# An attention graph kernel on one core: its first two blocks of each layer select 36 and 24 of 62 columns on TensorE, in place of 18

## The chip, the cores and the metric

The kernel runs on one core of one Trainium2 chip. The metric is the time of one execution on the device in microseconds, given as the median of several runs. The engines are called PE (TensorE), DVE (VectorE), ACT (ScalarE), POOL (GpSimd) and SP (SyncE, which here only issues transfers).

## What is computed

A graph with 12500 nodes and 412500 edges goes through one edge network and three graph attention layers. Edges are sorted by their target node. One attention layer is:

```python
h = (x @ W.T).reshape(n, heads, ch)
a_s = (h * att_s[None]).sum(-1)
a_d = (h * att_d[None]).sum(-1)
logits = jax.nn.leaky_relu(a_s[src] + a_d[dst], neg_slope)
m = jax.ops.segment_max(logits, dst, num_segments=n)
ex = jnp.exp(logits - m[dst])
denom = jax.ops.segment_sum(ex, dst, num_segments=n)
alpha = ex / (denom[dst] + 1e-16)
out = jax.ops.segment_sum(alpha[:, :, None] * h[src], dst, num_segments=n)
```

The costly part is h[src]: for each of the 412500 edges one row of 32 features of its source node is needed, with its score a_s. The edge network ahead of the layers needs x[src] in the same way.

## The kernel before

**Tiling.** The edges lie on 128 partitions with 3224 columns each, cut into NB = 52 blocks of CB = 62 columns. The three attention layers each run over the 52 blocks, in ROUNDS = 26 rounds of two; blocks alternate between two buffers (k = 0, 1), which are the two halves of the tile ringg (slotg[k], 62 rows of ROW = 36 values per partition).

**Two ways to fetch a row.** The first PG = 44 columns of a block are gathered by POOL (gather, L753; each column is one indirect DMA, L764, from table_d in HBM, with source indices that SP loads into index). The last KG = 18 columns are selected by PE: a node number is split into a position on 128 partitions and a column of 98, of which seven are told apart (C2 = 7) by a matmul with a one-hot, and the other 14 (C1 = 14) by a mask on DVE. Columns are selected two at a time, a pair; a block has KP = 9 pairs. The table stands in SBUF as parts, two pieces of each value.

- ACT (turn, L1150) makes a pair's one-hot: seven Square activations of the source keys against a constant (L1160, tile apart, a ring of three) and one Relu (L1166, tile onehot_t, a ring of two). Keys of a block are broadcast to all partitions by SP (load_keys, L625, from keys_d into keyb[k]). After four pairs of a block (AHEAD1, L1170) it stops for the exp of the block before (exps, L1148), and then makes the other five.
- PE (fetch_block, L990) does 28 matmuls for a pair (L1001) into one of three PSUM buffers (RS = 3, L67), when the one-hot is there and DVE has read the pair three before.
- DVE (columns, L1639) multiplies the product by the mask onehot_c1 (L1648, made for a block by c1_of, L1635) and sums over 14 (L1652) into the block's buffer. scores (L1658) then makes the attention score of the 18 selected columns (L1663, L1668); gathered rows bring theirs with them.

**The order on DVE.** window (L1739) takes one block k: the mask for block + 2, then blockg (L1685) with pairs of the next block between its steps: pair 0, then the wait for the block's gathers, logits (L1705), softmax inputs for ACT (L1715), the running sums of the target scores for the next block (spread_ad, L1675, which waits for adb), pair 1, the weights (L1726), and 34 scans (L1731) with a pair after each five. After the scans the block's sum is given to SP, which stores it to scan_d (one_round, L674). Pair 8 and the scores of the next block end the window.

**The order on POOL.** At a layer's start POOL scatters the 98 columns of the target scores (L768 into ad_d), fetches one row of adn_d, and gathers block 0 and block 1. From round 1 on it waits before each block for its indices (s_ind) and for the store of the same buffer two blocks ago (s_st), and gathers 44 columns. After block 51 it waits for the last stores and fetches the 98 node rows from scan_d, of which the next layer's table is made.

**The order on SP.** Indices, flags and keys of blocks 0 and 1 are loaded as the layer before ends. Then come the table stores, the row of ad_d, the loads of adb, and the rounds: wait for the keys' last reader (s_ohb), load keys of block + 2, wait for the block's gathers, load indices of block + 2, wait for the block's sum, store it, load flags and adb of block + 2.

The table is made quarter by quarter as the node rows arrive. PE may select as soon as parts is written, while POOL is still to scatter.

## Time and profile before

| | us |
|---|---|
| median of 3 runs | 13237.85 |
| lowest, highest | 13237.3, 13259.96 |
| the profiled execution, whole | 13233.13 |
| its span | 13231.4 |
| POOL busy | 9892.4 (75%) |
| PE busy | 11460.5 (87%) |
| ACT busy | 8848.7 (67%) |
| DVE busy | 7430.2 (56%) |

The span is that of the profiled execution, and 1.7 us lie around it. Busy is time in which an instruction of the engine runs. Issuing a transfer and waiting are not busy. The edge network takes the first 3640 us, and the three attention layers about 3150 us each.

### The profile page before, as it was taken

The numbers are of one execution on the slowest core, as the hardware profiler recorded it, in microseconds if no ns is written. First come the engines' busy times: TensorE is split into PE (matmuls) and PEld (weight loads), VectorE is DVE, ScalarE is ACT, GpSimd is POOL, SyncE is SP. The second block draws the span as 40 slices with busy tenths as digits, with TensorE's granted clock in tenths as the row PEclk, the third lists the DMA queues.
The fourth block names the chain that finished last, engine by engine and source line by source line (L and its number), as shares of the span: only waits on it lengthen the run. The fifth ranks groups of instructions, "written<-read, shape, count | busy, mean of one in ns | idle before, by whom it ended". The sixth has DMA issues, their size and how long they took to land.

```text
span 13231.4 us, 185135 instructions
## 1 busy us (share of the span) xinstructions
PE 11460.5 (87%) x58489; PEld 10130.9 (77%) x58489; DVE 7430.2 (56%) x16114; ACT 8848.7 (67%) x15866; POOL 9892.4 (75%) x10436
## 2 busy tenths in 40 slices
PE   2899999999929999999946999999982999999994
PEld 2677777777728888888846888888882888888883
DVE  3455555555526666666644666666662666666664
ACT  0567777677627777777735777777772777777773
POOL 6777777777677777777777777777777777777776
PEclk9999999999969999999978999999996999999997
DMA  7233333333212222222211222222211222222221
GB/s 229 61 68 70 66 74 66 69 66 74 57 23 50 49 49 49 49 49 49 49 39 30 49 49 49 49 49 49 49 45 24 50 49 49 49 49 49 49 49 34
DMA packets 977477, 736.85 MB, mean 56 GB/s; under 512 B 700545, under 2 KB 915169, under 8 KB 956259
## 3 DMA queue, kind: packets, MB, share of 16 engines
q1 hardware_dynamic: 590305, 496.50, 13.4%
q0 software_dynamic: 331488, 181.76, 9.6%
q10 hardware_dynamic: 55456, 56.30, 1.3%
q14 instruction: 176, 1.44, 0.0%
q8 instruction: 52, 0.85, 0.0%
HBM read 430.33 MB, written 303.39 MB: 55 GB/s over the span
## 4 chain that ended last, share of the span: by engine, by line
POOL 36%; PE 32%; issue 17%; ACT 6%; DMA 4%; DVE 3%; ACTq 0%; POOLq 0%; DVEq 0%; SPq 0%
POOL ringg L764 29%; PE psum L1001 15%; PE psum L891 11%; POOL nd_all L764 3%; PE psum L923 3%; DMA scan_d<-ringg 2%; POOL ad_d L768 2%; PE psum L934 2%; ACT apart L1057 2%; ACT apart L1160 2%; DMA ringg<-table_d,index 1%; ACT xt_sb L1076 1%; PE psum L912 1%; ACT onehot_t L1166 1%; DVE ringg L1731 1%
## 5 line engine op out<-in xcount | busy, mean ns | idle before, releaser
L1001 PE MATMUL psum<-parts,onehot_t 128*128 128x448 f32 x39312 | 8203.5, 371 | 683.6 <-ACT onehot_t L1166 515.6
L1001 PEld LDWEIGHTS psum<-parts,onehot_t 128*128 128x128 f32 x39312 | 7535.8, 192 | 1350.9 <-ACT onehot_t L1166 573.0
L764 POOL DMA_INDIRECT ringg<-table_d,index x6864 | 6484.7, 945 | 2091.7 <-issue 2085.0
L1160 ACT ACTIVATE apart<-keyb,iota_key 128x256 bf16<-128x256 f16 x9828 | 4055.7, 494 | 0.0
L1166 ACT ACTIVATE onehot_t<-apart,onesn 128x1792 fp32r<-128x1792 bf16 x1404 | 2520.0, 1795 | 1038.3 <-PE psum L1001 1024.5
L764 POOL DMA_INDIRECT ring<-in_x,index x2600 | 2484.7, 956 | 803.9 <-issue 774.2
L1648 DVE TENSOR_TENSOR xt_sb<-psum,h_sb 128x896 f32<-128x896 f32 x1404 | 1518.1, 1081 | 1596.6 <-PE psum L1001 1576.5
L891 PE MATMUL psum<-parts,onehot_t 128*128 128x448 f32 x8736 | 1912.8, 370 | 51.6 <-DVE parts L1423 51.6
L891 PEld LDWEIGHTS psum<-parts,onehot_t 128*128 128x128 f32 x8736 | 1598.1, 189 | 172.2 <-issue 60.9
L1652 DVE TENSOR_REDUCE ringg<-xt_sb 128x64 f32<-128x896 f32 x1404 | 1525.1, 1086 | 47.8
L1731 DVE TENSOR_TENSOR_SCAN ringg<-psum,sumc,ringg 128x62 f32<-128x62 f32 x5304 | 1371.3, 327 | 5.5
L1438 DVE TENSOR_TENSOR picked<-psum,ringg 128x448 f32<-128x448 f32 x624 | 389.9, 625 | 1394.6 <-PE psum L891 1382.9
L1076 ACT ACTIVATE xt_sb<-psum 96x512 f32<-96x512 f32 x832 | 486.6, 585 | 806.6 <-PE psum L912 792.7
L1148 ACT ACTIVATE psum<-ex_in 128x248 f32<-128x248 f32 x156 | 59.6, 382 | 1403.4 <-DVE ex_in L1715 1403.4
L1705 DVE TENSOR_TENSOR lg<-ringg,adb 128x124 f32<-128x124 f32 x156 | 58.7, 376 | 1646.6 <-DMA ringg<-table_d,index 1646.6
L1057 ACT ACTIVATE apart<-keyb,iota_key 128x256 bf16<-128x256 f16 x2184 | 903.2, 498 | 108.0 <-DMA keyb<-keys_d 108.0
L934 PEld LDWEIGHTS psum<-w_sb,h_sb 128*128 128x128 f32 x3328 | 437.6, 190 | 301.5 <-issue 202.4
L923 PE MATMUL psum<-xt_sb,w_sb 96*64 96x256 f32 x3328 | 542.7, 405 | 120.6 <-ACT xt_sb L1076 120.6
L1454 DVE TENSOR_TENSOR_SCAN ring<-same,fillc,ringg 128x62 f32<-128x62 f32 x1664 | 581.7, 350 | 90.3 <-DMA same<-flags_d 40.8
L1062 ACT ACTIVATE onehot_t<-apart,onesn 128x1792 fp32r<-128x1792 bf16 x312 | 559.0, 1792 | 61.4 <-PE psum L891 50.4
L912 PE MATMUL psum<-ident,ring 128*96 128x128 f32 x3328 | 499.6, 273 | 55.5 <-DVE ring L1454 54.6
L934 PE MATMUL psum<-w_sb,h_sb 128*128 128x64 f32 x3328 | 542.3, 285 | 0.0
(228 smaller groups left out, 4556.6 us busy)
## 6 DMA issues: line engine op xcount, KB each, us to landing
scan_d<-ringg SPq DMA_DIRECT2D x156, 1116.0 KB
ringg<-table_d,index POOLq DMA_INDIRECT x6864
keyb<-keys_d SPq DMA_DIRECT2D x156, 576.0 KB, 5.8
xd_d<-ringg ACTq DMA_DIRECT2D x1, 51584.0 KB, 169.4
ringg<-xd_d SPq DMA_DIRECT2D x52, 992.0 KB
scan_d<-nd_all SPq DMA_DIRECT2D x52, 992.0 KB, 4.6
ring<-in_edge_attr SPq DMA_DIRECT2D x49, 992.0 KB
ring<-in_x,index POOLq DMA_INDIRECT x2600
```

Of the source, the lines that this page charges most:

```text
L764: pool.indirect_dma_start(out=rows, out_offset=None, in_=table, in_offset=bass.IndirectOffsetOnAxis(ap=index, axis=0)).then_inc(signal, 16)
L891: last = pe.matmul(sel0_ps[t % 2], onehot_t[:, (k * KP0 + t // 2) % RT, c, t % 2 * P:(t % 2 + 1) * P], parts0[:, part, c * C1 * D:(c + 1) ...
L912: last = pe.transpose(t_ps[i % 2][0:3 * D, q * P:(q + 1) * P], slot0[k][:, GW * i + j, :], ident[:, :])
L923: last = pe.matmul(h_ps[g % 2][h * HID:(h + 1) * HID, 0:2 * P], w1_sb[:, :], xt_sb[0:3 * D, g % 2, 2 * h * P:2 * (h + 1) * P], start=True, ...
L934: last = pe.matmul(v_ps[m % 2][:, j:j + 2, :], h_sb[:, g % 2, q * P:(q + 1) * P], w2_sb[:, :], start=True, stop=True)
L1001: last = pe.matmul(sel_ps[i % RS][:, t, :], onehot_t[:, (k0 + i) % RT, c, t * P:(t + 1) * P], parts[:, part, c * C1 * FG:(c + 1) * C1 * FG ...
L1057: last = act.activation(apart[:, (k * KP0 + q) % RE, c, :], keys, ACT.Square, bias=iota_key[:, c:c + 1])
L1160: last = act.activation(apart[:, i % RE, c, :], keys, ACT.Square, bias=iota_key[:, c:c + 1])
L1166: act.activation(onehot_t[:, (k0 + i) % RT, :, :], apart[:, i % RE, :, :], ACT.Relu, scale=-1.0, bias=onesn[:, 0:1]).then_inc(s_ohc, 1)
L1648: tt(picked, prod, onehot_c1[:, k, 2 * i:2 * i + 2, :].unsqueeze(2).broadcast_to([P, 2, FG, C1]), ALU.mult).then_inc(s_pick, 1)
L1652: dve.reduce_sum(rows[:, :, 1:HW - 1], picked.rearrange("p a (h k) c -> p (a h) k c", h=2), X).then_inc(s_row, 1)
L1731: last = dve.tensor_tensor_scan(rows[:, :, c], ex[:, 0, h, 0:n], rows[:, :, c], sumc[:, c:c + 1], ALU.mult, ALU.add)
```

## The change

For block 0 of each attention layer, PE selects 18 more columns (9 pairs, XP[0]) and POOL gathers 26; for block 1, PE selects 6 more (3 pairs, XP[1]) and POOL gathers 38. All other blocks stay as they are. The keys of these columns (26 to 43, of which block 1 uses the last six) form two key sets of their own, numbers 52 and 53 (NB and NB + 1), after the 52 of the blocks; they are made in the setup with the others, so that 972 columns of keys are made for 936.

The pairs come in the order: block 0's added nine, block 0's own nine, block 1's added three, block 1's own nine, then as before. The added set of block 0 is loaded into key buffer 0, block 0's own set into buffer 1. SP loads the added set of block 1 into buffer 0 when ACT has made nine pairs, ahead of its wait for the scatters, and block 1's own into buffer 1 when ACT has made 18, behind the loads of adb. DVE takes all 18 pairs of block 0 and their scores before spread_ad, and the three added ones of block 1 in the first window, before its pair 0 and the wait for block 0's gathers. The waits that count gathers, pairs, masks and key loads are shifted to match. The parts of the diff that only size tensors by the new number of keys are left out here.

```diff
@@ -66,7 +66,13 @@
-    assert NB * KP % 6 == 0 and 2 * KP % 6 == 0
+    XP = (KP, 3)
+    XC = (2 * XP[0], 2 * XP[1])
+    PAIRS = NB * KP + XP[0] + XP[1]
+    SETS = NB + 2
+    KEYS = SETS * KG
+    assert PAIRS % 6 == 0 and 2 * KP % 6 == 0 and (2 * KP + sum(XP)) % 6 == 0 and all(p % 3 == 0 for p in (KP, *XP))
+    assert PG >= 2 * KG
     def before_reuse(i, n0, ring):
...
@@ -643,12 +649,12 @@
-                        sp.wait_ge(s_g[l - 1][k], 16 * PG * ROUNDS)
+                        sp.wait_ge(s_g[l - 1][k], 16 * (PG * ROUNDS - XC[k]))
...
-                        sp.wait_ge(s_ohb, l * NB * KP)
-                    load_keys(k, k)
+                        sp.wait_ge(s_ohb, l * PAIRS)
+                    load_keys(NB if k == 0 else 0, k)
...
@@ -656,6 +662,9 @@
+                first = l * PAIRS
+                sp.wait_ge(s_ohb, first + XP[0])
+                load_keys(NB + 1, 0)
...
@@ -663,13 +672,13 @@
+                sp.wait_ge(s_ohb, first + XP[0] + KP)
+                load_keys(1, 1)
...
                 def store_sum(k, j0, n, blocks):
...
-                first = l * NB * KP
                 def one_round(k, j0, gathered, blocks, n1, keys=None, compared=None):
...
@@ -687,10 +696,10 @@
                 with sp.Fori(0, ROUNDS - 1) as r:
...
-                        one_round(k, r * (2 * CB) + k * CB, (r + 1) * (16 * PG), r * 2 + (done + k + 1), CB,
-                                  r * 2 + (k + 2), r * (2 * KP) + (first + (k + 1) * KP))
+                        one_round(k, r * (2 * CB) + k * CB, r * (16 * PG) + 16 * (PG - XC[k]), r * 2 + (done + k + 1), CB,
+                                  r * 2 + (k + 2), r * (2 * KP) + (first + sum(XP) + (k + 1) * KP))
...
-                    one_round(k, (NB - 2 + k) * CB, ROUNDS * 16 * PG, done + NB - 1 + k, 0)
+                    one_round(k, (NB - 2 + k) * CB, 16 * (ROUNDS * PG - XC[k]), done + NB - 1 + k, 0)
...
@@ -832,7 +841,7 @@
-                    gather(table_d, k, PG, lambda j: slotg[k][:, j, :], s_g[l][k])
+                    gather(table_d, k, PG - XC[k], lambda j: slotg[k][:, j, :], s_g[l][k])
                 with pool.Fori(1, ROUNDS) as r:
...
@@ -987,10 +996,10 @@
-            def fetch_block(n0, k0):
...
-                for i in range(KP):
+            def fetch_block(n0, k0, pairs=KP):
...
+                for i in range(pairs):
...
@@ -1008,13 +1017,15 @@
-                first = l * NB * KP
...
-                fetch_block(first, 0)
-                fetch_block(first + KP, KP)
+                n0 = l * PAIRS
+                for k in range(2):
+                    for pairs in (XP[k], KP):
+                        fetch_block(n0, n0 - l * PAIRS, pairs)
+                        n0 += pairs
                 with pe.Fori(1, ROUNDS) as r:
...
-                        fetch_block(r * (2 * KP) + (first + k * KP), k * KP)
+                        fetch_block(r * (2 * KP) + (n0 - 2 * KP + k * KP), k * KP)
...
@@ -1147,15 +1158,15 @@
-                def turn(n0, k, k0, pairs, use):
+                def turn(n0, k, k0, pairs, use, skip=0):
...
-                            act.wait_ge(s_keyb[k], use + l * (16 * ROUNDS))
+                            act.wait_ge(s_keyb[k], use + l * (16 * (ROUNDS + 1)))
...
-                        keys = keyb[:, k, 2 * i:2 * i + 2, :].rearrange("q i p -> q (i p)")
+                        keys = keyb[:, k, 2 * (skip + i):2 * (skip + i) + 2, :].rearrange("q i p -> q (i p)")
...
@@ -1166,23 +1177,26 @@
-                first = l * NB * KP
+                first = l * PAIRS
...
-                turn(first, 0, 0, range(KP), 16)
+                turn(first, 0, 0, range(XP[0]), 16)
+                turn(first + XP[0], 1, XP[0], range(KP), 16)
+                turn(first + XP[0] + KP, 0, XP[0] + KP, range(XP[1]), 32, KP - XP[1])
+                first += sum(XP)
...
-                    turn(first + (b + 1) * KP, k1, k1 * KP, range(AHEAD1), ((b + 1) // 2 + 1) * 16)
+                    turn(first + (b + 1) * KP, k1, k1 * KP, range(AHEAD1), ((b + 1) // 2 + 2) * 16)
...
                 with act.Fori(1, ROUNDS - 1) as r:
...
-                        turn(n1, 1 - k, (1 - k) * KP, range(AHEAD1), (r + (k + 1)) * 16)
+                        turn(n1, 1 - k, (1 - k) * KP, range(AHEAD1), (r + (k + 2)) * 16)
...
-                turn(first + (NB - 1) * KP, 1, KP, range(AHEAD1), ROUNDS * 16)
+                turn(first + (NB - 1) * KP, 1, KP, range(AHEAD1), (ROUNDS + 1) * 16)
...
@@ -1393,7 +1407,9 @@
-            link(dve.tensor_copy(flat[0].rearrange("p (b j) -> p b j", j=KG), src_v))
+            early_v = src_i[:, 0:2 * CB].rearrange("p (b j) -> p b j", j=CB)[:, :, PG - KG:PG]
+            mark(dve.tensor_copy(flat[0][:, 0:NB * KG].rearrange("p (b j) -> p b j", j=KG), src_v))
+            link(dve.tensor_copy(flat[0][:, NB * KG:KEYS].rearrange("p (b j) -> p b j", j=KG), early_v))
...
@@ -1623,20 +1639,20 @@
-                first = l * NB * KP
+                first = l * PAIRS
                 def one_block(v, b):
...
-                def c1_of(b, m):
+                def c1_of(b, m, order=None):
...
-                    dve.wait_ge(s_keys, b + (l * NB + 1))
...
-                def columns(n0, k, wanted):
+                    dve.wait_ge(s_keys, l * SETS + order if order else b + (l * SETS + 3))
...
+                def columns(n0, k, wanted, m=None, at=0):
...
@@ -1645,32 +1661,34 @@
-                        tt(picked, prod, onehot_c1[:, k, 2 * i:2 * i + 2, :].unsqueeze(2).broadcast_to([P, 2, FG, C1]),
+                        own = 2 * i if at == 0 else KG + at + 2 * i
+                        tt(picked, prod, onehot_c1[:, k if m is None else m, own:own + 2, :].unsqueeze(2).broadcast_to([P, 2, FG, C1]),
...
-                        rows = slotg[k][:, PG + 2 * i:PG + 2 * i + 2, :].rearrange("p a (h k) -> p (a h) k", h=2)
+                        rows = slotg[k][:, PG + at + 2 * i:PG + at + 2 * i + 2, :].rearrange("p a (h k) -> p (a h) k", h=2)
...
-                def scores(blocks, k, selected):
+                def scores(blocks, k, selected, p0=PG):
...
-                    rows = slotg[k][:, PG:CB, :].rearrange("p j (h k) -> p j h k", h=2)[:, :, :, 1:HW - 1]
-                    tt(scored.rearrange("p j (h k) -> p j h k", h=2), rows,
-                       att_ps.rearrange("p (h k) -> p h k", h=2).unsqueeze(1).broadcast_to([P, KG, 2, FK]),
+                    made = scored[:, 0:CB - p0, :]
+                    rows = slotg[k][:, p0:CB, :].rearrange("p j (h k) -> p j h k", h=2)[:, :, :, 1:HW - 1]
+                    tt(made.rearrange("p j (h k) -> p j h k", h=2), rows,
+                       att_ps.rearrange("p (h k) -> p h k", h=2).unsqueeze(1).broadcast_to([P, CB - p0, 2, FK]),
...
-                        dve.reduce_sum(slotg[k][:, PG:CB, HW - 1:ROW:HW], scored.rearrange("p j (h k) -> p j h k", h=2),
+                        dve.reduce_sum(slotg[k][:, p0:CB, HW - 1:ROW:HW], made.rearrange("p j (h k) -> p j h k", h=2),
...
-                        dve.reduce_sum(slotg[k][:, PG:CB, HW - 1], scored, X).then_inc(s_score, 1)
+                        dve.reduce_sum(slotg[k][:, p0:CB, HW - 1], made, X).then_inc(s_score, 1)
...
-                        dve.tensor_copy(slotg[k][:, PG:CB, ROW - 1], slotg[k][:, PG:CB, HW - 1]).then_inc(s_score, 1)
+                        dve.tensor_copy(slotg[k][:, p0:CB, ROW - 1], slotg[k][:, p0:CB, HW - 1]).then_inc(s_score, 1)
                 def spread_ad(k, n, use, blocks, first=False):
...
@@ -1738,24 +1756,31 @@
                 def window(r, k, ahead=True):
-                    n1 = r * (2 * KP) + (first + (k + 1) * KP)
-                    if ahead:
+                    n1 = r * (2 * KP) + (first + sum(XP) + (k + 1) * KP)
+                    early = isinstance(r, int) and r + k == 0
+                    if ahead and not early:
...
-                    dve.memset(slotg[1 - k][:, PG:CB, 0:ROW:HW], 1.0)
-                    blockg(k, CB, (r + 1) * (16 * PG), r * 2 + (done + k), r * 2 + (done + k + 1),
+                    dve.memset(slotg[1 - k][:, PG - XC[1] if early else PG:CB, 0:ROW:HW], 1.0)
+                    if early:
+                        columns(first + XP[0] + KP, 1, range(XP[1]), 0, -XC[1])
+                        c1_of(2, 0)
+                    blockg(k, CB, r * (16 * PG) + 16 * (PG - XC[k]), r * 2 + (done + k), r * 2 + (done + k + 1),
...
-                    scores(r * 2 + (done + k + 1), 1 - k, n1 + KP)
...
-                c1_of(0, 0)
-                c1_of(1, 1)
+                    scores(r * 2 + (done + k + 1), 1 - k, n1 + KP, PG - XC[1] if early else PG)
...
+                c1_of(NB, 0, 1)
+                c1_of(0, 1, 2)
...
-                dve.memset(slotg[0][:, PG:CB, 0:ROW:HW], 1.0)
-                columns(first, 0, range(KP))
-                scores(done, 0, first + KP)
+                dve.memset(slotg[0][:, PG - XC[0]:CB, 0:ROW:HW], 1.0)
+                columns(first, 0, range(XP[0]), 0, -XC[0])
+                c1_of(NB + 1, 0, 3)
+                columns(first + XP[0], 0, range(KP), 1)
+                c1_of(1, 1, 4)
+                scores(done, 0, first + XP[0] + KP, PG - XC[0])
...
```

## Rows read from the trace of the kernel before

**Rows 1.** The page: totals, released chain, two ACT and SP groups.

```profile
PE 11460.5 (87%) x58489; PEld 10130.9 (77%) x58489; DVE 7430.2 (56%) x16114; ACT 8848.7 (67%) x15866; POOL 9892.4 (75%) x10436
...
POOL 36%; PE 32%; issue 17%; ACT 6%; DMA 4%; DVE 3%; ACTq 0%; POOLq 0%; DVEq 0%; SPq 0%
...
L1160 ACT ACTIVATE apart<-keyb,iota_key 128x256 bf16<-128x256 f16 x9828 | 4055.7, 494 | 0.0
...
keyb<-keys_d SPq DMA_DIRECT2D x156, 576.0 KB, 5.8
```

**Rows 2.** Groups by line, first layer, 3912 to 6771: count, busy, mean, idle.

```profile
L1001 PE MATMUL psum<-parts,onehot_t 128*128 128x448 f32 x12768 | 2663.4, 371 | 215.3 <-ACT onehot_t L1166 173.0 <-DVE xt_sb L1648 42.3
...
L764 POOL DMA_INDIRECT ringg<-table_d,index x2288 | 2162.1, 945 | 697.3 <-issue 695.7 <-DMA scan_d<-ringg 1.5
```

**Rows 3.** Timeline of POOL: start, duration (us), then idle before. Block starts.

```profile
3912.44 0.96 POOL L764 DMA_INDIRECT ringg<-table_d,index  x1 [0.30 <-issue]
...
3967.38 0.95 POOL L764 DMA_INDIRECT ringg<-table_d,index  x1 [0.30 <-issue]
...
4022.37 0.94 POOL L764 DMA_INDIRECT ringg<-table_d,index  x1 [0.30 <-issue]
...
6770.55 0.94 POOL L764 DMA_INDIRECT ringg<-table_d,index  x1 [0.30 <-issue]
...
7059.21 0.96 POOL L764 DMA_INDIRECT ringg<-table_d,index  x1 [0.31 <-issue]
```

**Rows 4.** Busy per stretch: length, PE, PEld, DVE, ACT, POOL, granted clock, DMA.

```profile
3806.00:3815.00 9.00, 8.35 (x33) 7.60 (x33) 1.39 (x5) 0.55 (x1) 6.87 (x8) 0.75 0.02 1
3815.00:3877.00 62.00, 61.64 (x305) 56.80 (x303) 20.50 (x20) 48.42 (x82) 47.07 (x50) 1.00 0.02 2
4085.00:4140.00 55.00, 52.79 (x252) 48.49 (x252) 35.04 (x70) 41.87 (x74) 41.59 (x45) 0.97 0.21 50
```

**Rows 5.** Timeline of PE: bursts of selection matmuls, first and second layer.

```profile
3806.65 69.99 PE L1001 MATMUL psum<-parts,onehot_t 128*128 128x448 f32 x336 [12.87 <-DVEq L1754]
3918.94 7.85 PE L1001 MATMUL psum<-parts,onehot_t 128*128 128x448 f32 x28 [42.30 <-DVE xt_sb L1648]
3975.82 4.47 PE L1001 MATMUL psum<-parts,onehot_t 128*128 128x448 f32 x11 [49.02 <-ACT onehot_t L1166]
...
6952.17 70.71 PE L1001 MATMUL psum<-parts,onehot_t 128*128 128x448 f32 x336 [12.83 <-DVEq L1754]
```

**Rows 6.** Timeline of DVE: setup, first pairs, scores, adb, logits.

```profile
251.56 1.13 DVE L1399 SCALAR_TENSOR_TENSOR dst_f<-dst_f 128x936 f32<-128x936 f32 x1
...
3814.39 1.09 DVE L1648 TENSOR_TENSOR xt_sb<-psum,h_sb 128x896 f32<-128x896 f32 x1 [7.43 <-PE psum L1001]
...
3859.69 1.09 DVE L1648 TENSOR_TENSOR xt_sb<-psum,h_sb 128x896 f32<-128x896 f32 x1 [3.45 <-PE psum L1001]
...
3862.72 0.75 DVE L1668 TENSOR_REDUCE ringg<-nd_all 128x36 f32<-128x576 f32 x1
3916.82 0.47 DVE L1680 TENSOR_TENSOR_SCAN adb<-flagb,adb 128x62 f32<-128x62 f32 x2 [53.34 <-DMA adb<-ad_d]
...
3968.42 0.37 DVE L1705 TENSOR_TENSOR lg<-ringg,adb 128x124 f32<-128x124 f32 x1 [48.50 <-DMA ringg<-table_d,index]
```

**Rows 7.** Timeline of ACT: the one-hot of the third pair.

```profile
3814.45 1.79 ACT L1166 ACTIVATE onehot_t<-apart,onesn 128x1792 fp32r<-128x1792 bf16 x1 [9.29 <-PE psum L1001]
```

**Rows 8.** Issues of SP: a key load and the store of block 0.

```profile
3916.25 0.35 SPq L627 DMA_DIRECT2D keyb<-keys_d  x1
...
4004.87 0.37 SPq L670 DMA_DIRECT2D scan_d<-ringg  x1
```

**Rows 9.** The chain in order of time: a settled block's store.

```profile
4169.15 4.10 DMA scan_d<-ringg
```

**Rows 10.** Timeline of DVE, then of POOL, before the first layer.

```profile
3687.11 1.09 DVE L1547 TENSOR_TENSOR ring<-nd_all,b_sb 128x896 f32<-128x896 f32 x1 [38.72 <-DMA nd_all<-scan_d,end_i]
...
3687.33 1.69 POOL L764 DMA_INDIRECT nd_all<-scan_d,end_i  x1 [0.30 <-issue]
```

More of the change, by code:

```diff
@@ L106, in gnn_program @@
     flags_d = nc.dram_tensor("flags_d", (2, EP), F32, kind="Internal").ap()
-    keys_d = nc.dram_tensor("keys_d", (NB * KG, P), F16, kind="Internal").ap()
+    keys_d = nc.dram_tensor("keys_d", (KEYS, P), F16, kind="Internal").ap()
     dst_d = nc.dram_tensor("dst_d", (P, W * W), F32, kind="Internal").ap()
@@ L133, in gnn_program @@
         assert RE * 2 * C2 * P * 2 <= COLS * 4
-        KT = -(-NB * KG // P)
+        KT = -(-KEYS // P)
         keys_t = sb("keys_t", [P, KT, P], F16)
-        c1s = sb("c1s", [P, NB, KG], F16)
+        c1s = sb("c1s", [P, SETS, KG], F16)
         iota_key = sb("iota_key", [P, C2])
@@ L291, in gnn_program @@
         att_ps = psum[:, 512:512 + D]
-        scored = nd_all[:, 0:KG * D].rearrange("p (j f) -> p j f", f=D)
+        scored = nd_all[:, 0:2 * KG * D].rearrange("p (j f) -> p j f", f=D)
         h_ps = [psum[:, (2 + k) * 512:(3 + k) * 512] for k in range(2)]
@@ L436, in gnn_program @@
         s_out = sem("s_out")
-        flat = [dst_f[:, i * NB * KG:(i + 1) * NB * KG] for i in range(3)]
+        flat = [dst_f[:, i * KEYS:(i + 1) * KEYS] for i in range(3)]
         block = ctx.enter_context(nc.Block())
@@ L552, in _ @@
             sp.wait_ge(s_keyt, KT)
-            whole = NB * KG // P
+            whole = KEYS // P
             sp.dma_start(keys_d[0:whole * P, :].rearrange("(m q) p -> q m p", q=P),
                          keys_t[:, 0:whole, :]).then_inc(s_keyd, 16)
-            sp.dma_start(keys_d[whole * P:NB * KG, :], keys_t[0:NB * KG - whole * P, whole, :]).then_inc(s_keyd, 16)
+            sp.dma_start(keys_d[whole * P:KEYS, :], keys_t[0:KEYS - whole * P, whole, :]).then_inc(s_keyd, 16)
             sp.wait_ge(s_srcd, 16)
@@ L877, in _ @@
             for m in range(KT):
-                n = min(P, NB * KG - m * P)
+                n = min(P, KEYS - m * P)
                 pe.transpose(t_ps[m // 4][0:n, m % 4 * P:(m % 4 + 1) * P], flat[2][:, m * P:m * P + n],
@@ L1403, in _ @@
             for m in range(KT):
-                n = min(P, NB * KG - m * P)
+                n = min(P, KEYS - m * P)
                 dve.tensor_copy(keys_t[0:n, m, :], t_ps[m // 4][0:n, m % 4 * P:(m % 4 + 1) * P]).then_inc(s_keyt, 1)
@@ L1765, in _ @@
                 window(ROUNDS - 1, 0, ahead=False)
-                blockg(1, CB, ROUNDS * 16 * PG, done + NB - 1, done + NB)
+                blockg(1, CB, 16 * (ROUNDS * PG - XC[1]), done + NB - 1, done + NB)
                 dve.tensor_copy(mrep[:, :].rearrange("p (h k) -> p h k", h=2),
```

## The prediction

> **What bounds the kernel now.** I read the totals and the released chain first [rows 1], then the groups of one attention layer's gather stretch [rows 2], then the POOL instructions one by one [rows 3]. In the totals PE looks like the bound (87% busy against 75% for POOL), and that misleads. POOL's idle time is nearly all called "issue": it stands between two gathers and waits for nobody. In the first layer 2288 gathers hold POOL busy for 2162.1 us and idle for 697.3 us, of which 695.7 us is issue [rows 2]. The starts of the first and the last gather give the true price: (6770.55 - 3912.44) / 2287 = 1.250 us per gather [rows 3], which is 55.0 us for a block of 44. Block boundaries fall at 3912.44, 3967.38 and 4022.37, 55 apart each time, so POOL never waits for a buffer. PE in the same stretch still has 215.3 us of idle time, most of it behind ACT [rows 2], and by the code ACT stands there before the exp of a block, whose input waits for that block's gathers. The layer's pace is POOL's.
>
> The released chain also names PE and the store of scan_d [rows 1]. But all of POOL's waits for scan_d in the layer's 2288 gathers come to 1.5 us [rows 2]: where the chain steps from a store to a gather it names the latest signal, not a wait that cost anything.
>
> At a layer's start the picture is different. POOL still scatters 98 columns of ad_d until 3912, while PE has its operand from 3806.65 on [rows 5]. PE selects 12 pairs (9 of block 0, 3 of block 1) in 69.99 us, and is then out of buffers: up to 3975.82 it does one pair more and idles for 42.30 + 49.02 = 91.3 us [rows 5].
>
> **The change part by part.** Pairs are counted below in the order in which the new code takes them: 0 to 8 are block 0's added ones, 9 to 17 its own, 18 to 20 block 1's added ones, 21 to 29 its own.
>
> *Removed:* block 0 gathers 26 columns for 44, block 1 gathers 38 for 44. That is 24 gathers per layer, 24 x 1.250 = 30.0 us, 90.0 us in three layers. As POOL runs from the first scatter to the last gather without a wait, every later gather of the layer starts earlier by the gathers gone ahead of it, if POOL still finds nothing to wait for.
>
> *Added on PE and ACT:* 12 pairs per layer. DVE takes pairs at 3814.39 and, eight later, at 3859.69 [rows 6], so one costs 5.66 us, and 12 cost 68 us. They fit into PE's 91.3 us of idle time. What counts is the deadline, and I work it out in the first layer's times. Block 0's gathers end 18 x 1.250 = 22.5 us earlier, so its logits, now at 3968.42 [rows 6], can start at 3945.9. Before that DVE must have taken pair 21. With the cadence kept, pair 17 is ready at 3814.39 + 17 x 5.66 = 3910.6. Its product and sum and the scores over 36 columns (at most twice the 0.75 us of 18, two operations [rows 6]) end at 3915.9, before the adb load lets DVE go on at 3916.8 [rows 6]. Pair 21 is ready at 3933.3 and taken by 3935.5. That is 10.4 us ahead of the gathers. In the second layer PE starts 107.0 us ahead of the first gather (6952.17 to 7059.21), against 105.8 us here [rows 3, 5]: the same picture, and the first layer is the tighter one.
>
> *The next deadline* is the store that frees slot 0 for block 2. From logits to store issue took 36.5 us in block 0 (3968.42 to 4004.87), with a slow pair on PE after its idle time [rows 6, 8]. So the store is issued at 3982.4 at the latest and lands 4.1 us later, as a settled one does [rows 9], at 3986.5. POOL ends block 1's gathers at 3912.44 + 64 x 1.250 = 3992.4. The margin shrinks from 13.4 us (4009.0 to 4022.37) to 5.9 us, but it stays. Block 1's own pairs are done at about 3981.6 (PE now goes on 7.4 us after the logits, at 3975.82, so then at 3953.3, and does five pairs of 5.66 us), its scores at 3986, its gathers at 3993: no wait. Its store comes near 4030, with the next user of the slot at 4047.4. From there PE needs 9 x 5.66 = 51 us for each block's 55 and falls back into the old rhythm, where it is busy for 52.8 us of 55 [rows 4].
>
> *Moved or added waits on SP.* The load of block 1's added keys waits for the keys of ACT's ninth pair, made by 3814.45 + 6 x 5.66 = 3848 [rows 7], and what stands behind it on SP waits for the scatters' end at 3912 anyway, so it holds nobody. Block 1's own keys are loaded behind the adb loads, where a key load goes out at 3916.25 today [rows 8]; it lands after 5.8 us [rows 1], at 3922.1. ACT writes the one-hot of pair 2 at 3814.45 and so that of pair 20 at 3814.45 + 18 x 5.66 = 3916.3, and begins pair 21's keys 1.8 us later, at 3918.1 [rows 7]. It then waits 4 us, and 2.9 us (4055.7 us over 1404 pairs [rows 1]) + 1.8 us of work later the one-hot is ready at 3926.8, while PE is free for it at 3927.6. Cost: nothing, and even 10 us more would stay under the gathers. Queued behind this load on SP is only the first round, whose next act is due at 3945.
>
> *Added on DVE:* 12 products and sums of 2.2 us and two small comparisons per layer, in the stretch in which it idles now; cost zero on the path. In the setup 972 key columns stand for 936: 4% on 12 operations of at most 1.13 us [rows 6], and one small copy, so 0 to 0.7 us; I take 0. The two comparisons read two SBUF operands. In an earlier stretch such a DVE operation (3687.11, 1.09 us) stands over a gather of 1.69 us [rows 10], where one takes 0.95 [rows 3]. I bound this at 0 to 0.9 us a layer and take 0.
>
> The sum: the profiled execution took 13233.13 us (span 13231.4). 13233.13 - 90.0 = 13143.2. The median of the runs lies 4.7 us above it, so I predict 13148 us for the median, 0.68% faster. A change below 0.2% (26 us) could not be told from none here.
>
> **The rivals.**
>
> *A margin is used up (partial gain).* If block 0's store lands late, POOL waits before block 2, once per layer, and each us beyond 5.9 costs 3 us in all. For 5 to 15 us of lateness past the margin: 13163 to 13193. For it: two margins shrink. Against it: every link has a row of its own.
>
> *The added DVE work holds POOL back.* 12 x 2.17 = 26 us per layer of the 30 would go, leaving 12 us: 13226, within 0.2%. The row of the 1.69 us gather speaks for some such effect. Against it: block 0's 44 gathers, with DVE almost idle, take 54.94 us, and block 1's, with DVE working through nine pairs, 54.99 us [rows 3]. So this work costs POOL nothing.
> The Trainium skill ("SBUF — State Buffer", "Who interferes with whom") states that a DVE instruction with two SBUF inputs contends with a GpSimd instruction that reads SBUF. By that rule only the two added comparisons could cost POOL time, at most 0.9 us a layer, and the sum would be 13148 to 13151 us. By that rule, the trace agrees in the one long gather, and it shows nothing of it in the pairs, whose product reads PSUM.
>
> *PE is late and nothing is gained.* If the first 22 pairs cost 7.9 us each, as one pair after long idle does now (7.85 us) [rows 5], pair 21 is taken 36 us after the logits' new time; less the margin of 5.9, POOL waits 30 us, and the time stays near 13238.
>
> *Slower.* The same place, PE at the lower of its two clock levels (1.2 GHz in place of 2.4) through the whole opening burst. A pair would cost 11.3 us, twice 5.66; pair 21 is ready near 3806.65 + 22 x 11.3 = 4055, 112 us late including DVE; POOL waits 106 us and has saved 30: 76 us per layer, 13238 + 228 = 13466 us. The old kernel, which needs 13 pairs by 3968, would not feel this. It decides from 7.9 us per pair up. Against it: the granted clock is 0.75 in the first 9 us and 1.00 in the 62 us after them, and 0.97 in a settled block [rows 4]; the change fills the idle time after which the pair was slow.
>
> **How the numbers follow.** Full gain 0.82; a margin used up 0.08; DVE against POOL 0.03; PE late, nothing gained 0.04; slower 0.03. The first case's own span is 13143 to 13151 with the unknown costs (0.9 x 3 and 0.7 us above, and the 4.7 us between profile and median below), and a few us for a median of three runs. Reaching into the partial gain I set 13139 to 13172. Faster by over 0.2%: 0.91; within 0.2%: 0.06; slower by over 0.2%: 0.03.
>
> **What would show it.** Right: 2264 gathers per layer at 1.250 us with no wait but issue; the first burst of PE some 20 pairs or more without a gap; logits of block 0 near 3945.9 when the layer's first gather is at 3912.4; the store at about 3982; the layer's length down by 30 us each time. Wrong: a POOL row with an idle time behind the store of scan_d at block 2; DVE's logits behind PE and not behind the gather; gathers above 1.25 us in the opening; a granted clock below 1 in the burst. If the layers shrink by less than 29 us, the first such row says where.

## The result, and the profile after

| | before | after |
|---|---|---|
| median of the runs compared | 13237.58 us (4 runs, 13236.29 to 13259.96) | 13151.74 us (4 runs, 13148.8 to 13154.34) |
| the profiled execution, whole (its span) | 13233.13 (13231.4) | 13151.13 (13149.4) |

The kernel after takes 0.9934 of the time of the one before, interval [0.9921, 0.9946]: 85.8 us less. I had predicted 13148 us, which is 3.7 us below what came.

The first lines are from the page of the profile after: busy time and instructions of each engine, the released chain by engine, then groups of instructions (count, busy us, mean ns, idle before) and the key loads. They answer to [rows 1].

```profile
PE 11640.9 (89%) x59497; PEld 10302.0 (78%) x59497; DVE 7517.4 (57%) x16193; ACT 9011.6 (69%) x16154; POOL 9827.8 (75%) x10364
...
POOL 34%; PE 34%; issue 16%; ACT 6%; DMA 4%; DVE 3%; ACTq 0%; POOLq 0%; DVEq 0%; SPq 0%
...
L1010 PE MATMUL psum<-parts,onehot_t 128*128 128x448 f32 x40320 | 8382.3, 370 | 414.1 <-ACT onehot_t L1177 375.3
...
L773 POOL DMA_INDIRECT ringg<-table_d,index x6792 | 6418.7, 945 | 2069.8 <-issue 2061.3
L1171 ACT ACTIVATE apart<-keyb,iota_key 128x256 bf16<-128x256 f16 x10080 | 4158.8, 493 | 8.6 <-DMA keyb<-keys_d 8.6
...
keyb<-keys_d SPq DMA_DIRECT2D x162, 576.0 KB
```

POOL has 72 instructions fewer (10364 for 10436), ACT 252 key tables more (10080 for 9828), PE 1008 matmuls more. POOL is 65 us less busy and PE 180 us more, and the time still falls: the totals alone would have pointed the other way.

The group of gathers of the first layer, from the groups by line in the stretch 3905 to 6776, answers to [rows 2]: 24 gathers fewer, the same mean of 945 ns, and as before 1.5 us of idle time put down to scan_d (the usual 0.30 us ahead of a gather, five times).

```profile
L773 POOL DMA_INDIRECT ringg<-table_d,index x2264 | 2140.0, 945 | 689.9 <-issue 688.4 <-DMA scan_d<-ringg 1.5
```

The timeline of POOL (start, duration, idle before) answers to [rows 3]: the first gather of block 0, of block 1 and of block 2, the last of the layer, and the first of the second layer.

```profile
3917.57 0.96 POOL L773 DMA_INDIRECT ringg<-table_d,index  x1 [0.30 <-issue]
...
3950.04 0.94 POOL L773 DMA_INDIRECT ringg<-table_d,index  x1 [0.30 <-issue]
...
3997.49 0.95 POOL L773 DMA_INDIRECT ringg<-table_d,index  x1 [0.30 <-issue]
...
6746.25 0.94 POOL L773 DMA_INDIRECT ringg<-table_d,index  x1 [0.30 <-issue]
...
7035.77 0.96 POOL L773 DMA_INDIRECT ringg<-table_d,index  x1 [0.30 <-issue]
```

Block 0 lasts 32.47 us for its 26 gathers, block 1 47.45 us for its 38. Block 2 starts with the same 0.30 us of issue as any other gather: POOL waited for no buffer. From first to last gather the layer takes 2828.68 us, where it took 2858.11. The second takes 2829.41 for 2858.50, the third 2826.62 for 2856.01, so 29.4, 29.1 and 29.4 us are gone.

PE's opening is in two views. The stretches of the first layer (length, then busy time of PE, PEld, DVE, ACT and POOL, granted clock, DMA) answer to [rows 4], and the bursts in the timeline to [rows 5].

```profile
3811.00:3820.00 9.00, 8.17 (x30) 7.40 (x31) 1.02 (x5) 0.00 (x0) 6.87 (x8) 0.69 0.02 1
3820.00:3956.00 136.00, 135.84 (x672) 125.59 (x670) 56.50 (x64) 106.50 (x185) 103.38 (x108) 1.00 0.10 20
3956.00:4113.00 157.00, 154.29 (x755) 142.93 (x756) 103.33 (x207) 123.97 (x218) 118.62 (x126) 0.99 0.23 52
4113.00:4168.00 55.00, 51.68 (x249) 47.42 (x248) 35.03 (x71) 42.22 (x75) 41.59 (x45) 0.97 0.23 49
```

```profile
3811.83 144.01 PE L1010 MATMUL psum<-parts,onehot_t 128*128 128x448 f32 x700 [12.84 <-DVEq L1776]
3958.71 154.71 PE L1010 MATMUL psum<-parts,onehot_t 128*128 128x448 f32 x756 [2.87 <-ACT onehot_t L1177]
4116.75 52.79 PE L1010 MATMUL psum<-parts,onehot_t 128*128 128x448 f32 x252 [3.32 <-ACT onehot_t L1177]
```

Where PE did 12 pairs and then stood idle for 91.3 us, it now does 25 pairs in one burst of 144 us, idles for 2.87 us behind block 0, and does 27 more. In the first 9 us the granted clock is 0.69 (0.75 before), and after them 1.00, 0.99 and 0.97, at or close to the upper level of 2.4 GHz.

DVE in the same stretch (answers to [rows 6]): first pair, pair 17, the two operations of the scores, the adb scan, pair 21, and the logits of block 0.

```profile
3819.98 1.09 DVE L1665 TENSOR_TENSOR xt_sb<-psum,h_sb 128x896 f32<-128x896 f32 x1 [7.77 <-PE psum L1010]
...
3916.24 1.09 DVE L1665 TENSOR_TENSOR xt_sb<-psum,h_sb 128x896 f32<-128x896 f32 x1 [3.45 <-PE psum L1010]
...
3918.81 1.35 DVE L1681 TENSOR_TENSOR nd_all<-ringg,psum 128x1152 f32<-128x1152 f32 x1
3920.20 1.35 DVE L1686 TENSOR_REDUCE ringg<-nd_all 128x72 f32<-128x1152 f32 x1
3922.13 0.47 DVE L1698 TENSOR_TENSOR_SCAN adb<-flagb,adb 128x62 f32<-128x62 f32 x2 [0.58 <-DMA adb<-ad_d]
...
3938.94 1.09 DVE L1665 TENSOR_TENSOR xt_sb<-psum,h_sb 128x896 f32<-128x896 f32 x1 [3.18 <-PE psum L1010]
...
3951.30 0.38 DVE L1723 TENSOR_TENSOR lg<-ringg,adb 128x124 f32<-128x124 f32 x1 [10.14 <-DMA ringg<-table_d,index]
```

ACT's first key table of pair 21, which waits for block 1's own keys:

```profile
3926.11 2.91 ACT L1171 ACTIVATE apart<-keyb,iota_key 128x256 bf16<-128x256 f16 x7 [2.36 <-DMA keyb<-keys_d]
```

SP (answers to [rows 8]): the last store of the edge network, the key load of block 1, the store of block 0, and the next load of an index.

```profile
3643.64 0.34 SPq L547 DMA_DIRECT2D scan_d<-nd_all  x1
...
3921.05 1.25 SPq L633 DMA_DIRECT2D keyb<-keys_d  x2
...
3986.87 0.37 SPq L681 DMA_DIRECT2D scan_d<-ringg  x1
...
3998.73 0.33 SPq L637 DMA_DIRECT2D index<-src_d  x1
```

### The profile page after: what moved, and what is told of

Read it like the earlier page. It is cut to its first block, busy times and chain, and to the rows that moved or that the text cites. A ratio compares the mean times of both kernels' runs of the same rounds, so it can differ in the third digit from the quotient of the medians.

```text
span 13149.4 us, 187716 instructions
## 1 busy us (share of the span) xinstructions
PE 11640.9 (89%) x59497; PEld 10302.0 (78%) x59497; DVE 7517.4 (57%) x16193; ACT 9011.6 (69%) x16154; POOL 9827.8 (75%) x10364
## 4 chain that ended last, share of the span: by engine, by line
POOL 34%; PE 34%; issue 16%; ACT 6%; DMA 4%; DVE 3%; ACTq 0%; POOLq 0%; DVEq 0%; SPq 0%
POOL ringg L773 27%; PE psum L1010 17%; PE psum L900 11%; POOL nd_all L773 3%; PE psum L932 3%; DMA scan_d<-ringg 2%; POOL ad_d L777 2%; PE psum L943 2%; ACT apart L1068 2%; ACT apart L1171 2%; DMA ringg<-table_d,index 2%; PE psum L921 1%; ACT xt_sb L1087 1%; ACT onehot_t L1177 1%; DVE ringg L1749 1%
## 5 line engine op out<-in xcount | busy, mean ns | idle before, releaser
L1010 PE MATMUL psum<-parts,onehot_t 128*128 128x448 f32 x40320 | 8382.3, 370 | 414.1 <-ACT onehot_t L1177 375.3
L1010 PEld LDWEIGHTS psum<-parts,onehot_t 128*128 128x128 f32 x40320 | 7706.1, 191 | 1089.9 <-ACT onehot_t L1177 430.4
L773 POOL DMA_INDIRECT ringg<-table_d,index x6792 | 6418.7, 945 | 2069.8 <-issue 2061.3
L1171 ACT ACTIVATE apart<-keyb,iota_key 128x256 bf16<-128x256 f16 x10080 | 4158.8, 493 | 8.6 <-DMA keyb<-keys_d 8.6
L1177 ACT ACTIVATE onehot_t<-apart,onesn 128x1792 fp32r<-128x1792 bf16 x1440 | 2584.3, 1795 | 1068.1 <-PE psum L1010 1053.9
L1665 DVE TENSOR_TENSOR xt_sb<-psum,h_sb 128x896 f32<-128x896 f32 x1440 | 1557.4, 1082 | 1716.0 <-PE psum L1010 1695.9
L900 PE MATMUL psum<-parts,onehot_t 128*128 128x448 f32 x8736 | 1914.1, 370 | 51.7 <-DVE parts L1439 51.7
L900 PEld LDWEIGHTS psum<-parts,onehot_t 128*128 128x128 f32 x8736 | 1598.8, 189 | 173.0 <-issue 61.0
L1669 DVE TENSOR_REDUCE ringg<-xt_sb 128x64 f32<-128x896 f32 x1440 | 1564.3, 1086 | 49.1
L1068 ACT ACTIVATE apart<-keyb,iota_key 128x256 bf16<-128x256 f16 x2184 | 902.8, 497 | 109.2 <-DMA keyb<-keys_d 109.2
L1073 ACT ACTIVATE onehot_t<-apart,onesn 128x1792 fp32r<-128x1792 bf16 x312 | 558.8, 1791 | 62.3 <-PE psum L900 51.3
```

The source lines that it names most:

```text
L773: pool.indirect_dma_start(out=rows, out_offset=None, in_=table, in_offset=bass.IndirectOffsetOnAxis(ap=index, axis=0)).then_inc(signal, 16)
L900: last = pe.matmul(sel0_ps[t % 2], onehot_t[:, (k * KP0 + t // 2) % RT, c, t % 2 * P:(t % 2 + 1) * P], parts0[:, part, c * C1 * D:(c + 1) ...
L1010: last = pe.matmul(sel_ps[i % RS][:, t, :], onehot_t[:, (k0 + i) % RT, c, t * P:(t + 1) * P], parts[:, part, c * C1 * FG:(c + 1) * C1 * FG ...
L1068: last = act.activation(apart[:, (k * KP0 + q) % RE, c, :], keys, ACT.Square, bias=iota_key[:, c:c + 1])
L1171: last = act.activation(apart[:, i % RE, c, :], keys, ACT.Square, bias=iota_key[:, c:c + 1])
L1177: act.activation(onehot_t[:, (k0 + i) % RT, :, :], apart[:, i % RE, :, :], ACT.Relu, scale=-1.0, bias=onesn[:, 0:1]).then_inc(s_ohc, 1)
```

## The experiments

Every kernel below was timed against the kernel before on the same chip. That one took 13236.8 us for after_again, gathers_gone, selected_too and setup_only, 13237.0 for x33, x66, x99 and dve20, and 13240.2 for the three padded ones (pad2, pad10, before_pad10). XP holds the added pairs of blocks 0 and 1.

My theory: the layer's length is POOL's count of gathers at 1.25 us each, all that is added hides, and it hides as long as block 0's store is done when POOL comes to block 2. The rivals: POOL is held back in the opening by what was added on DVE; PE's later work sets the layer's pace and a part of the gain comes from elsewhere; the margin is already used up.

**The kernel after once more** (after_again), without an edit:

> The changed kernel once more, as a yardstick for the three beside it. Both theories: 13149 to 13155 us, 83 to 88 us under the kernel before. The sum in gathers was 90 us; if the missing 4 us are a property of the kernel they stay missing, if they are scatter of single executions this median can come out at 13148.

Measured 13148.08 us (13144.25 to 13151.68), ratio 0.9932 [0.9917, 0.9947]. It is 88.7 us faster than the kernel before, a little more than the 83 to 88 expected. The first comparison's 85.8 and this 88.7 both lie just under the forecast's 90.

**The setup alone** (setup_only): the kernel before, with 972 key columns made for 936 and none of the added ones used.

```diff
+    SETS = NB + 2
+    KEYS = SETS * KG
-    flat = [dst_f[:, i * NB * KG:(i + 1) * NB * KG] for i in range(3)]
+    flat = [dst_f[:, i * KEYS:(i + 1) * KEYS] for i in range(3)]
```

> The kernel before with the larger key tables of the change (972 key columns made in the setup for 936) and nothing else; the added sets are never read. Theory A (the setup costs what its operations cost, 0 to 0.7 us): 13238 us, ratio 1.0000 to 1.0001. Theory B (the shift of about 4.5 us that the changed kernel shows at the end of the edge network comes from the larger setup): 13241 to 13243 us, ratio 1.0003 to 1.0004.

Measured 13238.57 us, ratio 1.0 [0.9991, 1.001]: 1.8 us more than before, less than the interval can tell from nothing. The setup explains no part of the gain.

**The gathers alone** (gathers_gone): the kernel before, without those 24 gathers of each layer and without any selection in their place. It leaves these columns out of the result.

```diff
+    XG = (18, 6)
-                    gather(table_d, k, PG, lambda j: slotg[k][:, j, :], s_g[l][k])
+                    gather(table_d, k, PG - XG[k], lambda j: slotg[k][:, j, :], s_g[l][k])
```

> The kernel before without the 24 gathers per layer (18 of block 0, 6 of block 1) and with no selection in their place: those columns of the two blocks keep what was in the buffer. The pure effect of the gathers. Theory A (POOL's count of gathers sets the layer's length): 72 x 1.25 = 90 us less, 13147 to 13149 us. Rival (the pace comes from the store of the buffer or from PE, as the released chain has it): clearly less than 90 us, 13165 us and more.

Measured 13146.49 us, ratio 0.9931 [0.9916, 0.9946]: 90.3 us less, for the 72 x 1.25 = 90.0 of the forecast. The interval spans about 20 us to either side, so the rows have to carry the claim: in its profile the three layers are 28.0, 29.1 and 28.9 us shorter from first to last gather, and in that of after_again, with all the selection, 28.2, 29.1 and 28.8.

**The selection alone** (selected_too): the kernel after, but POOL gathers all 44 columns of each block. The 24 that PE selects as well go into a tile that nobody reads.

```diff
-                    gather(table_d, k, PG - XC[k], lambda j: slotg[k][:, j, :], s_g[l][k])
+                    gather(table_d, k, PG, lambda j: slotg[k][:, j, :] if j < PG - XC[k] else aside[:, k, j - (PG - XC[k]), :],
+                           s_g[l][k])
```

> The changed kernel with the 24 columns selected on PE and still gathered by POOL, but into a spare tile. The pure cost of the added selection, keys and waits. Theory A (all of it lies in the time in which PE waits for POOL): equal to the kernel before within 0 to 5 us, 13237 to 13243 us. Rival (part of the added 68 us of PE work per layer, or DVE's, is on the path): 13250 us or more; if DVE's added operations held POOL back for their whole length, 13237 + 78 = 13315 us.

Measured 13236.81 us, ratio 1.0 [0.9991, 1.0009]: 0.0 us from before. What was added on PE, ACT, DVE and SP, the setup with it, costs nothing that can be told, with about 12 us to either side. Its deadlines lie 22.5 us (block 0) and 30 us (block 1) later than those of the change, so this run prices the added work and not the narrower margins; for those the rows of the change itself speak, above all the 0.30 us ahead of block 2's first gather. From the timelines of its PE and DVE: the same long burst, then 25.91 us of idle time, and DVE waiting 33.20 us for the gathers.

```profile
3807.52 143.45 PE L1013 MATMUL psum<-parts,onehot_t 128*128 128x448 f32 x700 [13.03 <-DVEq L1779]
3976.88 23.32 PE L1013 MATMUL psum<-parts,onehot_t 128*128 128x448 f32 x103 [25.91 <-ACT onehot_t L1180]
...
3969.49 0.37 DVE L1726 TENSOR_TENSOR lg<-ringg,adb 128x124 f32<-128x124 f32 x1 [33.20 <-DMA aside<-table_d,index]
```

So the parts are -90.3 for the gathers and 0.0 for the rest, -90.3 together, and the whole was measured at -85.8 and -88.7.

**Other amounts** (x33, x66, x99). The added pairs are (3, 3), (6, 6) and (9, 9) in place of (9, 3): 12, 24 and 36 gathers fewer per layer.

```diff
-    XP = (KP, 3)
+    XP = (6, 6)
-                turn(first, 0, 0, range(XP[0]), 16)
+                turn(first, 0, 0, range(XP[0]), 16, KP - XP[0])
```

> Three added pairs in block 0 and three in block 1 (12 gathers per layer in place of 24 gone, 6 added pairs in place of 12). Theory A (each gather gone is worth 1.25 us while no deadline is missed): 13236.8 - 36 x 1.25 = 13192 us. Rival (the gain comes from filling PE's idle time, or only from the earlier start of block 0, which moves by 6 gathers): 22 us less, 13214 us.

> Six added pairs in block 0 and six in block 1: the same 24 gathers and 12 pairs as the change, with block 0's logits 6 gathers (7.5 us) later and the same end of block 1's gathers. Theory A: the store of block 0 lands about 41 us after the logits, at 1.0 + 32 x 1.25 + 41 = 82 us after the first gather, where POOL is done with block 1 after 64 x 1.25 = 80 us. So POOL waits 1 to 3 us for the store at block 2 of each layer: 13150 to 13157 us, and the trace shows that wait. Rival (no such deadline): exactly the change's time and no wait.

> Nine added pairs in block 0 and nine in block 1: 36 gathers per layer gone, 18 pairs added. If only gathers count: 13236.8 - 108 x 1.25 = 13102 us. Theory A (the pairs and the store have deadlines): DVE must take pair 27 before block 0's logits, at 3814.4 + 27 x 5.66 + 2.2 = 3969.4 in the first layer's times, 23.5 us behind the gathers; pair 34, which the store needs, is ready at 4006.9, the store lands at 4014.7, and POOL, done with 52 gathers at 3977.4, waits 37 us. Of 45 us saved 8 stay: 13210 to 13218 us, slower than the change although it gathers less.

| kernel | gathers fewer in all, x 1.25 us | measured: us, less than before, [ratio's interval] | not gained, us |
|---|---|---|---|
| x33 | 36: 45 us | 13189.75, 47.2 us [0.995, 0.9978] | -2.2 |
| x66 | 72: 90 us | 13152.31, 84.7 us [0.9919, 0.9952] | 5.3 |
| x99 | 108: 135 us | 13213.7, 23.3 us [0.9973, 0.9992] | 111.7 |

Block 0's store in x66 on SP, and the first gather of block 2 on POOL:

```profile
3993.77 0.37 SPq L681 DMA_DIRECT2D scan_d<-ringg  x1
...
3999.19 0.94 POOL L773 DMA_INDIRECT ringg<-table_d,index  x1 [0.76 <-DMA scan_d<-ringg]
```

POOL's wait is 0.76 us where issue alone takes 0.30. The margin is just gone, and costs 0.46 us here, 0.75 and 0.55 us in the two later layers (idle times of 1.05 and 0.85), and not the 1 to 3 that I had expected. These 1.8 us are less than the 5.3 of the table; the rest is not more than single executions differ by. With (9, 9), PE, SP and POOL in turn:

```profile
3808.35 382.20 PE L1010 MATMUL psum<-parts,onehot_t 128*128 128x448 f32 x1876 [13.07 <-DVEq L1776]
...
4013.04 0.37 SPq L681 DMA_DIRECT2D scan_d<-ringg  x1
...
4018.41 0.94 POOL L773 DMA_INDIRECT ringg<-table_d,index  x1 [40.66 <-DMA scan_d<-ringg]
```

PE works 382 us without a gap, so late that the store goes out at 4013.04 and POOL stands for 40.4 us over its issue time. In the two later layers the same gather waits 37.73 and 36.52 us. Less 0.30 of issue each, the three waits come to 114.0 us for the 111.7 of the table. Half as many gathers again are taken away as in the change, and three quarters of the gain are lost.

**Two-operand work on DVE beside the gathers** (dve20): in the kernel after, 20 more comparisons of the kind that c1_of makes, in the first window of each layer, 9 us of them in a row.

```diff
+                        for _ in range(20):
+                            link(tt(onehot_c1[:, 0, :, :], iota_c1[:, :].unsqueeze(1).broadcast_to([P, KG, C1]),
+                               one_block(c1s, 2).unsqueeze(2).broadcast_to([P, KG, C1]), ALU.is_equal))
                         c1_of(2, 0)
```

> The changed kernel with the comparison that builds a mask done 20 times more in each layer, in the first window, where DVE waits for block 0's gathers (each reads two operands in SBUF and takes 0.41 us). It asks what DVE work with two SBUF operands costs POOL, the port rule that was the second rival. Trainium skill, SBUF — State Buffer, Who interferes with whom: such an instruction contends with a GpSimd instruction that reads SBUF; if each held POOL back for its whole length, the layers would grow by 20 x 0.41 = 8.2 us, 25 us in all. Theory A (only a few hundredths of a us per gather hit, as rows of the kernel before show beside such operations): within 1 us per layer, 13148 to 13153 us, and the gathers beside the added operations take at most 1.05 us in place of 0.94.

Measured 13149.51 us, ratio 0.9934 [0.9918, 0.9951]. The comparisons on DVE, and then the gathers on POOL in the same time:

```profile
3935.63 9.07 DVE L1769 TENSOR_TENSOR h_sb<-iota_c,c1s 128x252 f32<-128x252 f16 x20
```

```profile
3936.41 0.94 POOL L773 DMA_INDIRECT ringg<-table_d,index  x1 [0.30 <-issue]
3937.66 1.03 POOL L773 DMA_INDIRECT ringg<-table_d,index  x1 [0.30 <-issue]
3938.99 1.07 POOL L773 DMA_INDIRECT ringg<-table_d,index  x1 [0.30 <-issue]
...
3944.46 1.06 POOL L773 DMA_INDIRECT ringg<-table_d,index  x1 [0.30 <-issue]
3945.82 0.94 POOL L773 DMA_INDIRECT ringg<-table_d,index  x1 [0.30 <-issue]
```

The gather that starts 0.8 us into the comparisons still takes 0.94 us, the next six take 1.03 to 1.07 (I had expected at most 1.05), and behind them it is 0.94 again. The two later layers show the same, with 1.06 to 1.17 us for seven gathers and 1.00 to 1.07 for six. From 3936.41 to 3945.82 seven gathers take 9.41 us, where 7 x 1.250 is 8.75: 0.7 us for 9 us of such work, about 0.12 per gather touched. The change adds two comparisons of 0.45 us (9.07 / 20) per layer, which by this rate is an estimated 0.1 us per layer.

**Longer pairs** (pad2, pad10, before_pad10): dummy matmuls in each of the first 22 pairs of a layer, 4 or 20 of them, and for comparison 20 in the first 13 pairs of the kernel before.

```diff
+                        for _ in range(10 if isinstance(n0, int) and n0 + i - l * PAIRS < 22 else 0):
+                            pe.matmul(sel_ps[i % RS][:, t, :], onehot_t[:, (k0 + i) % RT, 0, t * P:(t + 1) * P],
+                                      parts[:, 0, 0:C1 * FG], start=True, stop=True)
```

> The changed kernel with the first matmul of each column of a pair done twice more (4 more per pair, 0.20 us each) in the first 22 pairs of each layer: such a pair costs 6.47 us in place of 5.66. Theory A (the deadlines of the opening): pair 28, which the store of block 0 needs, comes 12.7 us later than in the changed kernel, of which the margin of 6.6 us covers a part. POOL waits about 6 us for the store at block 2 of each layer: 13148 + 18 = 13166 us. If PE's time in the opening did not matter at all: 13148 us. If all PE time were on the path: 13148 + 3 x 17.8 = 13201 us.

> The same with 20 more matmuls per pair in the first 22 pairs: 9.7 us per pair, beyond the 7.9 us from which the prediction's slower rival decides. Theory A: pair 21 is ready at 4022 in the first layer's times and pair 28 at 4062, the store lands at 4069.5, POOL has been done since 3992.4 and waits 77 us per layer: 13148 + 231 = 13379 us, 1.1% slower than the kernel before. If the opening had more slack than the sums say, less.

> The kernel before with the same 20 more matmuls in each of its first 13 pairs, those that PE does before block 0's gathers end. Theory A: pair 12 is ready at 3818.4 + 12 x 9.7 = 3935, and the logits wait for the gathers until 3968: no change, 13235 to 13240 us. It shows that the old opening had this time to spare and the new one uses it.

Measured: pad2 13170.3 us, ratio 0.9947 [0.993, 0.9965]; pad10 13385.49, ratio 1.011 [1.0092, 1.0128]; before_pad10 13240.44, ratio 1.0 [0.999, 1.001]. SP's store and POOL's gather in pad2:

```profile
3998.84 0.37 SPq L681 DMA_DIRECT2D scan_d<-ringg  x1
...
4004.32 0.95 POOL L773 DMA_INDIRECT ringg<-table_d,index  x1 [9.42 <-DMA scan_d<-ringg]
```

In pad10 the starts of two dummy groups on PE (4.85 us apart, two groups a pair, so 9.7 us per pair), then SP and POOL:

```profile
3819.20 2.18 PE L1009 MATMUL psum<-parts,onehot_t 128*128 128x448 f32 x10
...
3824.05 2.18 PE L1009 MATMUL psum<-parts,onehot_t 128*128 128x448 f32 x10
...
4071.36 0.37 SPq L681 DMA_DIRECT2D scan_d<-ringg  x1
...
4076.72 0.95 POOL L773 DMA_INDIRECT ringg<-table_d,index  x1 [78.70 <-DMA scan_d<-ringg]
```

The stretch 3830 to 4000 of pad10 by engine (columns as above), with the granted clock third from the end:

```profile
3830.00:4000.00 170.00, 170.00 (x843) 157.60 (x842) 41.89 (x42) 78.95 (x137) 127.61 (x133) 1.00 0.11 19
```

And PE in before_pad10, behind the same longer pairs:

```profile
3978.10 22.12 PE L1004 MATMUL psum<-parts,onehot_t 128*128 128x448 f32 x101 [39.76 <-ACT onehot_t L1169]
```

Slower pairs cost the old kernel nothing: PE still idles 39.8 us behind them. In the new one they move block 0's store, and POOL pays all of it that goes beyond the margin. pad10 is slower than the kernel before by 145 us, and the waits say why: 78.4 us over issue in the first layer, 77.4 in the second (77.66 at 7272.44, on a row that calls the wait issue; SP's store stands 5.75 us ahead of it), and 77.6 in the third (77.88 at 10469.56), 233.4 in all, less the 90 us of the gathers. In pad2 the waits of the three layers are 9.42, 7.66 and 5.18 us, or 21.4 over issue; it saved 69.9 us against the kernel before where after_again saved 88.7, 18.8 less. That is the mechanism of the slower rival, brought about by longer pairs. The clock was 1.00 in the stretch shown, so the lower level of 1.2 GHz itself was never seen in this burst, and what it would do there is worked out and not shown.

## Why the prediction was right

*The price of a gather* (24 x 1.250 = 30.0 us per layer). Right: 29.4, 29.1 and 29.4 us from first to last gather, 90.3 us in all with the gathers alone.

*The added pairs fit into PE's idle time.* Right. From first pair to pair 17 DVE took 3916.24 - 3819.98 = 96.26 us, 5.66 us per pair, the cadence of the forecast. selected_too puts the price of all added work at 0.0 us.

*The deadline of pair 21.* Right. I had the logits 33.5 us after the layer's first gather and pair 21 done 10.4 us before them. They came 33.7 us after it (3951.30 - 3917.57), and DVE, done with pair 21, had by then waited 10.14 us, by its row for the gathers.

*The next deadline, block 0's store.* The conclusion held, one term of it did not. The store went out 69.3 us after the first gather, for at most 70.0. But I had it land 4.1 us later, and that term was too small. Where POOL does wait, the gather starts 5.42 us after the store's issue in x66, 5.37 in x99, 5.48 in pad2 and 5.36 in pad10 (5.34 to 5.75 over all three layers of the four). The row of [rows 9] was misread: it shows no gather that waited for a store. In POOL's timeline of the kernel before it ends with a gather in the middle of block 4, and the next one starts after the usual 0.30 us:

```profile
4172.30 0.94 POOL L764 DMA_INDIRECT ringg<-table_d,index  x1 [0.30 <-issue]
4173.55 0.94 POOL L764 DMA_INDIRECT ringg<-table_d,index  x1 [0.30 <-issue]
```

So block 2 could have started at 3986.87 + 5.4 = 3992.3, and POOL came at 3997.49. The margin is 5.2 us, for 5.9 foretold: the store was 0.7 us early, and that made up for a part of the 1.3 us missing from the landing. For the change itself this made no difference; of x66 it left nothing.

*Waits on SP and ACT.* Right: ACT waited 2.36 us for block 1's own keys, for 4 us foretold, and POOL's gathers covered it.

*Setup and two-operand comparisons, taken as 0.* Right within what can be told: 1.8 us with an interval that holds zero, and 0.1 us per layer. In [rows 10] a gather took 1.69 us beside one such instruction on DVE. The Trainium skill ("SBUF — State Buffer", "Who interferes with whom") states that a DVE instruction with two SBUF inputs contends with a GpSimd instruction that reads SBUF, and calls the contention for the shared port pair an exclusive lock. If that held a gather back for a whole comparison, it would be an estimated 0.45 us each time; the trace of dve20 agrees that the two contend, and puts the size at 0.12 us per gather.

*The rivals.* A margin is used up only from (6, 6) on, and from there each us of lateness is paid once per layer, as x99 shows. DVE holding POOL back falls with dve20 and selected_too. PE late with nothing gained lies between pad2 and pad10. I had put zero gain at 7.9 us per pair: along the line from pad2 (69.9 us faster than before at 6.47 us a pair) to pad10 (145.3 us slower at 9.7) it lies at an estimated 7.5 us. A part of the difference is another term that was too small: I had the store follow the logits by 36.5 us, and in the three kernels whose logits wait for PE and not for the gathers (x99, pad2, pad10) it follows them by 41.1 us in the first layer, since the last pairs ahead of the store come from PE too. In the change it is 35.6 us, and DVE waits 2.2 us for PE ahead of each of the last three of these pairs.

*The remainder.* For the profiled execution the sum gave 13143.2 us, and it took 13151.13, 7.9 more. The layers gave 0.6 to 0.9 us less than 30.0 each, 2.1 in all. That need not be a smaller price of a gather: against setup_only, which gathers as the kernel before does (2859.34, 2858.97 and 2856.73 us from first to last gather), they are 30.7, 29.6 and 30.1 us shorter. Another 4.6 us are in the edge network: its last store stands at 3643.64, and at 3639.09 in the profile before. In the eleven profiles of the experiments this row lies anywhere between 3636.79 (setup_only, with the longer setup) and 3644.55 (x66). x33, x66 and x99 have the same setup and lie at 3638.52, 3644.55 and 3640.16. It doesn't follow the edits, so I count it as scatter between executions; what in the edge network scatters was not looked into. The last 1.3 us lie between these stretches. The 4.7 us that I had added to come from this execution to the median took back 4.1 of the 7.9, since the median after lies only 0.6 us over its profiled execution, and 3.7 us are left. That the two kinds of scatter offset each other is luck; the part that was foretold is the 30 us per layer.

## What to carry to other kernels

Price a transfer engine by the distance between its starts, not by its busy time, and move its work to an engine that looks fuller in the totals, if that engine idles at that place. Then look for the next deadline rather than for a sum of busy time: here the gain was linear in the gathers (45, 90) up to the point at which a buffer's store went out late, and behind it each us of lateness counted once per layer, so that a half more took back three quarters of the gain. The measure to read for it is the slack between a store and the next user of its buffer. Take the time that a store needs from a place where an engine stands idle behind it (5.4 us here), not from a step of the chain that costs no idle time (4.1 us in [rows 9]).

Not tried: more pairs in the blocks after the second, where PE idles 2 to 3 us per block and could take a pair every other block. No kernel of this study that computes the whole result beat the change by more than the scatter.

## What the runs showed that I had not expected

- Beside 20 comparisons with two SBUF operands on DVE, 9 us in a row, a gather takes 0.12 us longer on POOL (1.06 for 0.94) and is not held back for the length of a comparison. The single gather of 1.69 us in [rows 10] stays unexplained.
- From the issue of a store of 1116 KB to the gather that waits for it 5.3 to 5.8 us pass, 0.3 of them issue, in twelve waits of four kernels.
- The last store of the edge network, whose own code no edit touches, goes out up to 7.8 us earlier or later from one kernel's profiled execution to another's. That is more than the whole miss of the forecast.
